# A graph layer: SyncE instead of ScalarE issues the load of each group's edge attributes

## The edit

The load of the attribute buffer leaves ScalarE's program, where it stood between the widening of the one-hot matrix and the second half of the row fetches. SyncE's program gets it, ahead of its row fetches of the same group, behind a wait for the same projection as before and one count on a semaphore. The last pass of a layer, in which SyncE fetches no rows, has its four loads in SyncE's program too.

```diff
+            def load_attr(l, i, s):
+                sp.wait_ge(edge_projected, done(l * GROUPS + RING * i + s))
+                sp.sem_inc(sp_passed, 1)
+                sp.dma_start(attr[:, s, :], attr_group(RING * (i + 1) + s)).then_inc(attr_loaded[s], 16)
+
             def fetch_pass(l, t, j, first_round=False, last_round=False):
                 for s in range(RING):
+                    load_attr(l, ROUND * t + j, s)
                     fetch_rows(l, t, j, s, first_round, last_round)
...
                     for j in range(ROUND):
                         fetch_pass(l, ROUNDS - 1, j, last_round=True)
+                    for s in range(RING):
+                        load_attr(l, ITERS - 1, s)
...
-            def load_attr(g, s, n):
-                act.wait_ge(edge_projected, done(n - RING))
-                act.dma_start(attr[:, s, :], attr_group(g)).then_inc(attr_loaded[s], 16)
...
                                 if not ending:
                                     widen_onehot(s, n, here)
-                                load_attr(4 * i + s + RING, s, n + RING)
```

## The program it belongs to

```python
Qh = (h @ wq).reshape(n, H, DH)
Kh = (h @ wk).reshape(n, H, DH)
Vh = (h @ wv).reshape(n, H, DH)
Eh = (edge_attr @ we).reshape(-1, H, DH)
s = jnp.sum(Kh[src] * Qh[dst] * Eh, axis=-1, keepdims=True) / np.sqrt(DH)
score = jnp.exp(jnp.clip(s, -5.0, 5.0))
msg = Vh[src] * score
wV = jax.ops.segment_sum(msg, dst, num_segments=n)
Z = jax.ops.segment_sum(score, dst, num_segments=n)
h_attn = (wV / (Z + 1e-06)).reshape(n, D)
h1 = layer_norm(h + (h_attn @ wo + bo), g1, be1)
ffn = jax.nn.relu(h1 @ w1 + b1) @ w2 + b2
return layer_norm(h1 + ffn, g2, be2)
```

## Where the time went without the edit

| what | value |
| --- | --- |
| median of the timed runs | 3946.6 us |
| the profiled execution's own time | 3954.13 us |
| span of the profile | 3952.2 us |
| PE busy | 2998.0 us (76%) |
| DVE busy | 2399.4 us (61%) |
| ACT busy | 1040.5 us (26%) |
| POOL busy | 2874.4 us (73%) |
| row fetches issued by SyncE | 8192 |
| row fetches issued by ScalarE | 4096 |
| attribute loads issued by ScalarE | 396, 256 KB each |

### One profiled run, no edit

The page is one execution under the profiler, slowest core; times in us unless marked ns, Lnnn a source line. Parts: engine busy times, 40 slices in busy tenths (PEclk is TensorE's granted clock), DMA queues, the critical chain, the costliest instruction groups (busy, mean ns, idle before and its releaser), DMA issues.

```text
span 3952.2 us, 99913 instructions
## 1 busy us (share of the span) xinstructions
PE 2998.0 (76%) x21512; PEld 2842.8 (72%) x21512; DVE 2399.4 (61%) x7951; ACT 1040.5 (26%) x2426; POOL 2874.4 (73%) x3044
## 2 busy tenths in 40 slices
PE   6778878877777777777767777787777778777776
PEld 5777777777677677677756777787767767777775
DVE  5566656566666665666645565666656665666666
ACT  4222222222222222222212222222222222222222
POOL 3777777777777777777647777777777777777774
PEclk8776767677777777777757766766767676676666
DMA  7334333333333333333323333333333333333332
GB/s 222 93 92 128 92 95 95 92 93 94 92 94 95 94 94 92 94 92 96 87 60 88 90 90 89 91 89 90 89 90 91 90 89 90 89 93 89 90 89 60
DMA packets 346978, 371.79 MB, mean 94 GB/s; under 512 B 199970, under 2 KB 244132, under 8 KB 346372
## 3 DMA queue, kind: packets, MB, share of 16 engines
q0 software_dynamic: 96960, 198.77, 20.7%
q10 hardware_dynamic: 200640, 142.24, 13.4%
q1 hardware_dynamic: 48900, 26.69, 2.3%
HBM read 329.29 MB, written 38.07 MB: 93 GB/s over the span
## 4 chain that ended last, share of the span: by engine, by line
POOL 45%; issue 20%; ACTq 14%; PE 12%; DVE 4%; ACT 2%; DMA 2%; POOLq 0%; DVEq 0%; SPq 0%
POOL kv L539 45%; ACTq L932 6%; PE q_bank L663 3%; ACTq L921 3%; PE e_bank L654 3%; PE acc_bank L674 2%; DMA kv<-kv_table,src_slot 1%; ACTq L888 1%; PE hid_bank L615 1%; ACTq L907 1%; PE t_bank L647 1%; ACTq L902 1%; ACTq L947 1%; DVE prod L1371 0%; ACTq L912 0%
## 5 line engine op out<-in xcount | busy, mean ns | idle before, releaser
L539 POOL DMA_INDIRECT kv<-kv_table,src_slot x3030 | 2871.0, 948 | 1019.4 <-issue 957.4
L654 PE MATMUL e_bank<-we_sb,attr 128*128 128x128 f32 x3132 | 707.8, 398 | 638.9 <-DVE prod L1371 452.3
L654 PEld LDWEIGHTS e_bank<-we_sb,attr 128*128 128x128 f32 x3132 | 621.3, 294 | 673.5 <-issue 673.2
L663 PE MATMUL q_bank<-q_win,onehot_t 80*128 80x64 f32 x6252 | 982.8, 324 | 15.6 <-issue 15.0
L663 PEld LDWEIGHTS q_bank<-q_win,onehot_t 80*128 80x128 f32 x6252 | 939.0, 237 | 77.0 <-issue 76.1
L674 PE MATMUL acc_bank<-msg,onehot_f 128*80 128x68 f32 x6252 | 720.4, 290 | 0.0
L674 PEld LDWEIGHTS acc_bank<-msg,onehot_f 128*80 128x80 f32 x6252 | 693.4, 206 | 0.0
L872 ACT CAST onehot_t<-t_bank 80x1024 f32<-80x1024 bf16 x393 | 395.1, 1005 | 1029.8 <-PE t_bank L647 575.2
L1371 DVE TENSOR_TENSOR prod<-kv,e_bank 128x512 f32<-128x512 f32 (+1 forms) x392 | 261.8, 668 | 507.6 <-DMA kv<-kv_table,src_slot 442.2
L1401 DVE TENSOR_TENSOR msg<-kv,iota_bank 128x512 f32<-128x512 f32 (+1 forms) x392 | 261.9, 668 | 455.6 <-ACT iota_bank L879 442.1
L879 ACT ACTIVATE iota_bank<-clip 128x32 f32<-128x32 f32 x392 | 78.8, 201 | 1342.5 <-DVE clip L1393 669.4
(11 more groups left out here) (137 smaller groups left out, 2414.9 us busy)
## 6 DMA issues: line engine op xcount, KB each, us to landing
sp_kv<-kv_table SPq DMA_DIRECT2D x8192, 0.5 KB
attr<-in_edge_attr_t ACTq DMA_DIRECT2D x396, 256.0 KB
act_kv<-kv_table ACTq DMA_DIRECT2D x4096, 0.5 KB
kv<-kv_table,src_slot POOLq DMA_INDIRECT x3030
sums<-carry ACTq DMA_DIRECT2D x392, 21.2 KB
q_win<-q_table ACTq DMA_DIRECT2D x392, 20.0 KB
sums<-zeros SPq DMA_DIRECT2D x2, 3400.0 KB, 12.6
nsum<-sums ACTq DMA_DIRECT2D x94, 68.0 KB
```

The costliest lines, as they stand in the source:

```text
L539: nc.gpsimd.indirect_dma_start(out=kv[:, s, t, :], out_offset=None, in_=kv_table[l][:, :], in_offset=bass.IndirectOffsetOnAxis(ap=src_slot ...
L654: last = pe.matmul(e_bank[:, t::TILES // 2, :], attr[:, s, t * P:(t + 1) * P], we_sb[:, l, :], start=True, stop=True)
L663: last = pe.matmul(q_bank[:, t, :], onehot_t[:, s % 2, t, :], q_win[:, s % 2, :], start=True, stop=True)
```

## Expected

GpSimd was taken to bound the kernel, 3030 gathers making some 3790 of 3947 us; ScalarE's relief pays 1 to 3 us and SyncE's added load stays within the period, giving 3946 us, range 3940 to 3972.

## Measured

The kernel needs nearly the same time, 0.39% more.

The changed kernel takes 3962.34 us, the median of 6 runs (3960.41 to 3966.04), against 3946.76 us before (6 runs, 3946.29 to 3950.72): a ratio of 1.0039, 95% interval 1.0026 to 1.0052. It is 0.4% slower, 15.6 us. The profiled execution of before took 3954.13 us, longer than any of the timed ones, and the profiled one after 3965.82, so the two spans differ by 11.8 us only.

What follows compares the result with a forecast made beforehand.

Steps and rivals of the forecast that it cites:

- a period of 9.69 us: GpSimd's time per group of edges: 7.75 gathers at 1.25 us each, claimed to bound the kernel.
- ScalarE's relief: One issue per group off ScalarE's queue, up to 90 us per layer; pays only behind each layer's last gather, 1 to 3 us together.
- SyncE needs 8.6 to 8.9 us a step before: SyncE's row fetches per group, running free: 8.9 us, and 8.6 us in layer 1.
- the new issue with its wait and count: Attribute load added to SyncE's queue, estimated from ScalarE's 0.46 at 0.55 us.
- 9.2 to 9.5 us, still below 9.69: SyncE's time per group with the load added, claimed to stay under GpSimd's period.
- some 5 us at the sixth part of a tile: Every sixth group, SyncE without its lead: 19.4 us less issuing, projection and landing leave about 5 us before use.
- The strongest other way: Rival: new step costs SyncE 1.2 us, SyncE sets the period at 9.9 us, about 4025 us; no chance of its own given.
- within 0.2%: Whole kernel: outcome of a time within 0.2% of before, given a chance of 0.68.
- 0.25 for slower: Whole kernel: chance given to a slower time; faster had 0.07.

## Looking back

### Why the prediction was wrong

The main cause of the 15.6 us: SyncE's step became longer than the period of the kernel. SyncE issues one sixth of a tile of row fetches per group of edges, 21 or 22 DMAs. Before, a round of 24 such steps took it 211.8 us (8.83 us a step) while GpSimd, which bounds the kernel, gathers 24 groups in 233.0 us (9.71 us a group). With the attribute load, the round takes 235.5 us (9.81 us a step) in layer 0. VectorE then waits for SyncE's rows, 109.1 us in 33 times against 6.6 us before, and the keys of layer 0's last group come 16.8 us later. With the wait and the load kept on SyncE but 18 rows per step fetched in place of 21 or 22, the kernel took 3944.0 us, and the loss was gone.

The points of the prediction:

- That GpSimd bounds the kernel before, with a period of 9.69 us, and ScalarE's relief brings next to nothing: right. The middle of layer 0 held 400 gathers per 500 us before; and of the up to 90 us that left ScalarE's queue per layer no gain clear of the noise showed: with the load off ScalarE and SyncE relieved of some row fetches the kernel took 3944.0 us, 2.5 less than the kernel before, ratio 0.9994 (0.9985 to 1.0003).
- That SyncE needs 8.6 to 8.9 us a step before, a step being its work for one group of edges: right, 8.83 in the loop of layer 0 and 8.70 in layer 1's (208.8 / 24).
- That "the new issue with its wait and count" costs 0.55 us, so that a step takes "9.2 to 9.5 us, still below 9.69": this is the step that failed. The step grew by 0.98 us, from 8.83 to 9.81. The estimate took the spacing of the load on ScalarE's queue, 0.46 us, and added 0.09 for the wait and the count; the block of register arithmetic, wait, count, address and load took 0.70 us on SyncE. Besides, nothing was allowed for the work already there, but each of the 21 row fetches took 228 ns to issue in place of 218, 0.20 us a step, and the loads of the row lists took 0.06 more in the round measured. The margin was 0.9 us a step, and the change used all of it and 0.1 more.
- That the wait for SyncE's own group's projection leaves some 5 us at the sixth part of a tile, beside 2 us of landing, and GpSimd's buffers absorb more: right where SyncE is fast enough. With this wait alone added to the kernel before, SyncE stood 274.6 us at it, the last fetch of a row tile was still issued 3.9 to 8.3 us ahead of its use from the fourth tile on, and the kernel took 3945.6 us, ratio 0.9997 (0.9988 to 1.0006). Whether the missing lead adds something in the changed kernel stays open. With the load issued for a nearer group behind an older projection, which allows three groups of lead, the kernel took 3956.4 us, 5.9 less, but its rounds were also some 1 us shorter, and TensorE waited 265.1 us for attribute loads that came late, which it never did in the changed kernel.
- The strongest other way had the mechanism, SyncE setting the period, but at 1.2 us a step and 4025 us. At 0.98 us the excess was 2.5 us a round and not 5, and in layer 1, where a round took 234 us, a reserve hid it: the last fetch of a row tile was issued 6 to 7 us ahead of its use early in that layer and 1.5 to 2.7 us late in it. When SyncE of the kernel before was given three short fetches more per step, no wait for the projection and no attribute load, the kernel took 4001.3 us: the time on the queue is enough by itself.

The forecast of 3946 us with an upper bound of 3972 held the measured time in its range, but "within 0.2%" at 0.68 did not come true. With an estimated margin of 0.2 to 0.5 us in a step of 9.7 us, 0.25 for slower was too little.

The Trainium skill, DMA: Bandwidth & Descriptors, section "Issuing engines are not separate DMA queues", says that starting DMAs from several engines saves only the sequencer's time to start them, "which is usually small relative to the DMA itself". The runs agree with the first half: with SyncE relieved of some row fetches the load could be issued there at no cost (3944.0 us). The second half fits a single DMA here but not many of them: a row of 512 bytes took 0.22 us of issue, and where VectorE waited for it it had landed 1 to 3 us later, but the issues of one queue follow one another, 0.312 us from one fetch to the next on SyncE, and 512 of them with their lists take 211.8 us of a 233.0 us round.

### What to carry to other kernels

A queue that issues hundreds of small DMAs has a capacity like an engine, though no busy share in the profile shows it: measure its own round, from one marker instruction to the next and less its waits, and compare it with the round of the engine that bounds the kernel before giving it more. Price the new work as the whole block, with the register arithmetic, wait, count and address around the issue, and keep some of the margin for a slower issue of what is already there. A reserve that was built up hides a rate that nearly suffices for a while, as in layer 1 here, but it doesn't change the rate; and taking work off a queue that isn't the limit brought nothing clear of the noise here.

### What the hardware showed that was not expected

The issue of a 512-byte row fetch on SyncE took 228 ns (median) in all three kernels in which SyncE also issues the 256 KB attribute loads, and 218 ns in the three in which ScalarE does. The views of that tile (minimum, median, maximum in ns) show first the changed kernel, then the kernel before with the wait for the projection added on SyncE, then the kernel before with three short fetches more in each step of SyncE:

```profile
L422 SPq DMA_DIRECT2D sp_kv<-kv_table x8192: 224/228/1460, 66.6 to 3885.8; - x200
```

```profile
L422 SPq DMA_DIRECT2D sp_kv<-kv_table x8192: 217/218/1458, 66.4 to 3863.9; - x200
```

```profile
L425 SPq DMA_DIRECT2D sp_kv<-kv_table x8192: 217/218/1135, 65.9 to 3922.3; - x200
```

From fetch to fetch it is 0.322 us in place of 0.312. ScalarE's own row fetches stayed at 235 ns with and without the loads on its queue. What makes the 10 ns was not tried.

The list load of SyncE (21 or 22 words into registers) takes 1.58 us and more, some 40 us of a round of 24 steps in every kernel. The Trainium skill, DMA: Bandwidth & Descriptors, section "Latency and other measured facts", gives a floor of about 600 ns for a `tensor_load`; these stand well above it. SyncE's loop also has a gap of 2.4 to 3.8 us at its branch, once per trip of 24 steps, before and after alike. Its first round is 4 to 6 us longer than the second in layer 0 (217.4 and 211.8 us before, 239.4 and 235.5 after); one list load in it took 4.8 us before and 5.7 after.
